# A graph network kernel: eps added on GpSimd, one step's weighted sums on TensorE, a seed for the rich step

## Chip and metric

One core of one Trainium2 chip. The metric is the time of the whole program in microseconds on the device; the median of three runs is shown.

## What is computed

For each of 32 graphs with 256 nodes and 128 features (x) and a sparse weighted adjacency (some 2% of the entries, and always the diagonal):

```python
m_j = x @ W1[:D]                       # of the neighbour
m_i = x @ W1[D:]                       # of the node itself ("own")
pre = m_j[:, None, :, :] + m_i[:, :, None, :] + b1
msg = gelu(layernorm(pre, g1, be1))
agg = einsum('bijo,bij->bio', msg, adjacency)
upd = layernorm(concat([x, agg], -1) @ W2 + b2, g2, be2)
out = layernorm(x + upd)               # the last one without gamma and beta
```

## The kernel before

The kernel does the messages only for neighbours with weights that are not zero. Each node's first 6 neighbours are ranked 0 to 5 ("levels"); nodes with more are "rich" and are collected in one extra tile of up to 128 rows. A graph n has four steps: step 0 takes levels 0 and 1, step 1 levels 2 and 3, step 2 levels 4 and 5, each for both halves of 128 nodes (4 tiles of 128x128, "slots"), and step 3 takes 3 slots of the rich nodes. Each step has its own PSUM bank `pre` and its own buffer of each kind.

The life of a step is this. VectorE makes onehot matrices out of ranks (L855, for step 3 L851). ScalarE writes the nodes' own part into the bank as a seed (L585); in step 3 TensorE does that instead, with a product of the selection and the own part that is broadcast over three slots (L458). TensorE adds the neighbours' rows, whose table is kept in three bf16 parts, by matmuls with the onehots (gather, L469). ScalarE squares each slot and sums it up (L597; each of these is an instruction and a read of the accumulator), and adds eps (L601). GpSimd raises to the power -0.5 (rsqrt, L682). VectorE multiplies by it and gamma (norm_slot, L871), TensorE adds beta (shift, L477), ScalarE does the gelu (L607) and VectorE multiplies each slot with its weights and sums it into `agg`, for step 3 into `agg_r` (acc_slot, L892 and L895).

The steps of one graph are staggered. In iteration i of a graph each engine does the gather and the squares of step i, the norm of step i - 2, the shift and the gelu of step i - 3 and the sums of step i - 4, so that the last ones belong to the graph before. ScalarE begins the iteration with the gelu, then the seed of step i + 1, then the squares of step i. Into the iterations is laid the rest, in an order written out by hand for each engine: for the next graphs the transfers, the mask (L723), its transposition, ranks (L356 to L358), the keys and codes of the weights (L628, L746, L756), the table (L366 to L376, L573 to L578) and the selection of rich nodes (L429, L434, copies L556 and L562); for the graph two before, the transposition of agg on TensorE in iteration 0 (transpose_agg, L500 for `agg_r`, L502 for `agg`), its copy (L634), the update's product in iteration 1 (L508 to L512), its squares (L641), eps (L645) and power (L688), the scaled update in iteration 2 (L665), and on GpSimd the three residual operations (L699, L702, L706). For the graph three before come the moments (L913, L919), eps (L650) and power (L713), and the output a graph later (L926, L657).

All engines run through this for graphs in pairs in a loop, with the first and the last graphs written out. All order between engines is by semaphores with counted values; a queue waits at its next instruction. A general path for inputs that don't fit is there behind a flag (general_pass) and isn't run with these data.

## Time and profile before

| | us |
|---|---|
| median of 3 runs | 529.87 (528.54 to 530.36) |
| the profiled execution, its time | 527.56 |
| its span, first to last instruction | 525.5 |
| busy in it: PE, DVE, ACT, POOL | 450.0, 481.1, 478.9, 259.8 |

TensorE's granted clock is at its full level (1.00) in all stretches up to 510 us. PE is TensorE, PEld its weight loads, DVE VectorE, ACT ScalarE, POOL GpSimd. In the views by order of time a row has its start in us from the span's start, its length in us, the engine, the line, the operation, the tiles written and read with shapes, how often it stands there in a row, and in brackets the time for which the engine was idle before it, with what ended that. The length of an instruction overlaps with the next one's; what it holds the queue for is the distance of two starts.

### The profile page before, as it was taken

The numbers are of one execution on the slowest core, as the hardware profiler recorded it, in microseconds if no ns is written. First come the engines' busy times: TensorE is split into PE (matmuls) and PEld (weight loads), VectorE is DVE, ScalarE is ACT, GpSimd is POOL, SyncE is SP. The second block draws the span as 40 slices with busy tenths as digits, with TensorE's granted clock in tenths as the row PEclk, the third lists the DMA queues.
The fourth block names the chain that finished last, engine by engine and source line by source line (L and its number), as shares of the span: only waits on it lengthen the run. The fifth ranks groups of instructions, "written<-read, shape, count | busy, mean of one in ns | idle before, by whom it ended". The sixth has DMA issues, their size and how long they took to land. (4 is left out here: it accounts for less than half of the span.)

```text
span 525.5 us, 19119 instructions
## 1 busy us (share of the span) xinstructions
PE 450.0 (86%) x5191; PEld 373.4 (71%) x5191; DVE 481.1 (92%) x2056; ACT 478.9 (91%) x2050; POOL 259.8 (49%) x319
## 2 busy tenths in 40 slices
PE   0388999999999999999999999999999999998851
PEld 0277887777878777777787777777787777787730
DVE  1659999999999999999999999999999999999981
ACT  0269999999999999999999999999999999999962
POOL 3012355554455564544554655445546555455563
PEclk9999999999999999999999999999999999999995
DMA  4011021122121111222211111222111111211101
GB/s 107 3 52 49 26 52 49 45 62 60 60 60 41 43 56 40 60 60 60 60 50 39 50 40 60 60 60 60 50 40 50 41 59 60 60 51 32 32 22 34
DMA packets 36765, 26.17 MB, mean 50 GB/s; under 512 B 2688, under 2 KB 36736, under 8 KB 36736
## 3 DMA queue, kind: packets, MB, share of 16 engines
q1 hardware_dynamic: 36736, 25.83, 17.1%
q8 instruction: 12, 0.20, 0.1%
q14 instruction: 17, 0.14, 0.1%
HBM read 21.63 MB, written 4.19 MB: 49 GB/s over the span
## 5 line engine op out<-in xcount | busy, mean ns | idle before, releaser
L682 POOL TENSOR_TENSOR rstd<-var,minus_half 128x4 f32<-128x4 f32 (+1 forms) x128 | 149.6, 1169 | 136.1 <-ACT var L601 136.1
L469 PEld LDWEIGHTS pre<-tab,onehot 128*128 128x128 bf16 x2880 | 169.8, 98 | 40.3 <-ACT pre L585 18.0
L469 PE MATMUL pre<-tab,onehot 128*128 128x128 bf16 x2880 | 182.7, 220 | 11.5 <-ACT pre L585 11.5
L871 DVE SCALAR_TENSOR_TENSOR pre<-pre,rstd,g1o 128x128 f32<-128x128 f32 x480 | 135.3, 348 | 2.2 <-issue 2.1
L597 ACT ACTIVATE squares<-pre 128x128 bf16<-128x128 f32 x480 | 128.6, 301 | 1.0 <-PE pre L469 0.9
L597 ACT ACTIVATION_READ_ACCUMULATOR squares<-pre 128x1 f32 x480 | 111.7, 233 | 0.0
L895 DVE SCALAR_TENSOR_TENSOR agg<-msg,wgt,agg 128x128 f32<-128x128 f32 x320 | 91.4, 342 | 0.0
L607 ACT ACTIVATE msg<-pre 128x512 f32<-128x512 f32 (+1 forms) x128 | 73.9, 578 | 0.2 <-PE pre L477 0.2
L458 PE MATMUL pre<-own,sel 128*128 128x384 f32 x128 | 49.0, 506 | 15.9 <-DVE onehot L855 12.6
L585 ACT COPY pre<-own 128x512 f32<-128x512 f32 x96 | 59.6, 621 | 0.4
L699 POOL TENSOR_TENSOR y<-upd,g2o 128x256 f32<-128x256 f32 x32 | 23.5, 735 | 70.0 <-issue 32.0
L855 DVE TENSOR_SCALAR onehot<-rank_t 128x512 bf16<-128x512 bf16 x192 | 53.2, 319 | 0.0
L477 PE MATMUL pre<-bias_rows,ones 128*128 128x512 bf16 (+1 forms) x128 | 46.9, 367 | 0.7 <-DVE pre L871 0.4
L706 POOL TENSOR_TENSOR y<-y,x_sb 128x256 f32<-128x256 f32 x32 | 23.3, 727 | 47.3 <-DVE agg L895 47.1
L458 PEld LDWEIGHTS pre<-own,sel 128*128 128x128 f32 x128 | 21.7, 189 | 34.1 <-DVE onehot L851 14.7
L601 ACT ACTIVATE var<-ssq,eps_o 128x4 f32<-128x4 f32 (+1 forms) x128 | 38.0, 297 | 4.2
L841 DVE SCALAR_TENSOR_TENSOR chosen<-rich_ps,own_rank,adj_r 128x256 f32<-128x256 f32 x96 | 41.0, 477 | 0.0
L434 PE MATMUL rich_ps<-adj_sb,sel 128*128 128x256 f32 x128 | 34.6, 393 | 0.0
L369 PE MATMUL tab_ps<-w1c,xt_sb 128*128 128x256 f32 x128 | 33.8, 387 | 0.0
L657 ACT ACTIVATE y_out<-y,shift,rstd 128x128 f32<-128x128 f32 x64 | 28.9, 521 | 3.3 <-DVE shift L926 3.3
L746 DVE SCALAR_TENSOR_TENSOR key_f<-adj_sb,payload,code 128x512 int32<-128x512 int32 x32 | 23.8, 745 | 6.8 <-ACT code L628 6.8
L688 POOL TENSOR_TENSOR rstd<-veps,minus_half 128x2 f32<-128x2 f32 x32 | 25.7, 804 | 4.8 <-ACT veps L645 4.6
(167 smaller groups left out, 1053.1 us busy)
## 6 DMA issues: line engine op xcount, KB each, us to landing
adj_sb<-in_adj SPq DMA_DIRECT2D x32, 256.0 KB, 2.7
xt_sb<-in_xt SPq DMA_DIRECT2D x32, 128.0 KB, 2.4
xt_late<-in_xt SPq DMA_DIRECT2D x32, 128.0 KB, 2.1
x_sb<-in_x SPq DMA_DIRECT2D x32, 128.0 KB, 2.3
out<-y_out SPq DMA_DIRECT2D x32, 128.0 KB, 1.8
w<-in_L_gnn_W SPq DMA_DIRECT2D x2, 128.0 KB, 2.3
bias<-in_L_gnn_b SPq DMA_DIRECT2D x2, 64.0 KB, 3.7
bias<-in_L_gnn_be SPq DMA_DIRECT2D x1, 64.0 KB, 4.3
```

Source lines behind the costliest of these rows:

```text
L458: pe.matmul(pre[T.bank][:, 0:T.kn, :], sel32[:, G.par, h, :], own[:, G.par, h, :].unsqueeze(1).to_broadcast([P, T.kn, O]), start=(h == 0), ...
L469: last = pe.matmul(pre[T.bank][:, q, :], pick, tab[:, G.par, part, jb, 0:O], start=False, stop=(jb == NH - 1 and part == 2), skip_group_ch ...
L477: pe.matmul(pre[T.bank][:, 0:T.kn, :], ones[:, :], bias_rows[:, 2, :].unsqueeze(1).to_broadcast([P, T.kn, O]), start=False, stop=True, ski ...
L585: nc.scalar.copy(pre[T.bank][:, :, :].rearrange("p (k h) o -> p k h o", h=NH), own[:, G.par].unsqueeze(1).to_broadcast([P, 2, NH, O])).the ...
L597: last = nc.scalar.activation(squares[:, T.buf, q, :], pre[T.bank][:, q, :], ACT.Square, accum_out=ssq[:, T.buf, q:q + 1])
L601: nc.scalar.activation(var1[:, T.buf, 0:kn], ssq[:, T.buf, 0:kn], ACT.Identity, bias=eps_o[:, 0:1]).then_inc(var_done, 1)
L607: nc.scalar.activation(msg[:, T.buf, 0:kn, :], pre[T.bank][:, 0:kn, :], ACT.Gelu).then_inc(gelu_done, 1)
L682: pool.tensor_tensor(rstd[:, T.buf, 0:kn], var1[:, T.buf, 0:kn], minus_half[:, 0:kn], ALU.pow).then_inc(rstd_done, 1)
L841: last = dve.scalar_tensor_tensor(chosen[:, G.par, q, :], rich_ps[:, 1, :], own_rank[:, q:q + 1], adj_r[:, :], ALU.is_equal, ALU.mult, acc ...
L855: last = dve.tensor_scalar(onehot_f[:, T.buf, q], rank_t[:, G.par], float(k - N), None, ALU.is_equal)
L871: ins = dve.scalar_tensor_tensor(pre[T.bank][:, q, :], pre[T.bank][:, q, :], rstd[:, T.buf, q:q + 1], g1o[:, :], ALU.mult, ALU.mult)
L895: ins = dve.scalar_tensor_tensor(a, msg[:, T.buf, q, :], w, a, ALU.mult, ALU.add)
```

## The change

It has four parts.

- The three kinds of adds of eps (L601, L645, L650) leave ScalarE. GpSimd does each of them as an add of two tiles just before its power, with a wait between the two.
- The sums of step 2 (levels 4 and 5) leave VectorE. GpSimd makes for each of the two levels a diagonal matrix of the nodes' weights for both halves (`make_diagonal`, 128x256 fp32), and `transpose_agg` adds four fp32 matmuls, the messages of step 2 by these diagonals, into the same PSUM tile.
- The own part of the rich step: TensorE makes it once (`rich_own`, two fp32 matmuls of 128 columns, after the gather of step 2) and ScalarE seeds three slots with it, after the squares of step 2. The broadcast product in `gather` goes.
- GpSimd's order: both first residual operations in iteration 2, the diagonals in iterations 1 and 3, and waits (`dve_step`) on VectorE's progress before them. In iteration 2 that wait is for the onehots and no longer for sums.

```diff
--- before.py
+++ after.py
...
 S = len(LEVELS)
...
+SUMMED = 2
 NBUF = S
...
     ALU, ACT, AX = mybir.AluOpType, mybir.ActivationFunctionType, mybir.AxisListType
-    KTOT = (S - 1) * BASE_TILES + RICH_SLOTS
+    KTOT = (S - 2) * BASE_TILES + RICH_SLOTS
 
...
         agg_t = sb("agg_t", [P, NH, P])
+        diag = sb("diag", [P, 2, 2, NH, P])
 
...
         seed_done = sem("seed_done")
+        own_r_psd = sem("own_r_psd")
         hi_done = sem("hi_done")
...
         acc_done = sem("acc_done")
+        diag_done = sem("diag_done")
         aggt_ps = sem("aggt_ps")
...
             wait(pe, wgtr_done, G.n - 1)
+            wait(pe, seed_done, S * (G.n - 1))
             for jb in range(NH):
...
 
+        def rich_own(G):
...
+            pe = nc.tensor
+            pe.wait_ge(rankr_done, G.n)
+            pe.wait_ge(sel32_done, G.n)
+            pe.wait_ge(own_done, G.n)
+            for h in range(NH):
+                last = pe.matmul(rich_ps[:, 0, 0:O], sel32[:, G.par, h, :], own[:, G.par, h, :], start=(h == 0), stop=(h == NH - 1))
+            last.then_inc(own_r_psd, 1)
...
         def gather(G, T):
...
             pe.wait_ge(tab_done, G.n)
-            if T.levels is None:
-                wait(pe, gelu_done, T.s - T.bank_back + 1)
-                pe.wait_ge(sel32_done, G.n)
-                for h in range(NH):
-                    pe.matmul(pre[T.bank][:, 0:T.kn, :], sel32[:, G.par, h, :], own[:, G.par, h, :].unsqueeze(1).to_broadcast([P, T.kn, O]),
-                              start=(h == 0), stop=False, skip_group_check=True)
-            else:
-                pe.wait_ge(seed_done, (S - 1) * (G.n - 1) + T.bank + 1)
+            pe.wait_ge(seed_done, T.s + 1)
             for q in range(T.kn):
...
             nc.tensor.wait_ge(tab_done, G.n)
-            nc.tensor.wait_ge(seed_done, T.s - B + 1)
+            nc.tensor.wait_ge(seed_done, T.s + 1)
             for q in range(T.kn):
...
                 nc.tensor.matmul(end_ps[:, 0, :, :], agg_r[:, :], sel_t[:, G.par], start=True, stop=False, skip_group_check=True)
+                nc.tensor.wait_ge(gelu_done, S * (G.n - 1) + SUMMED + 1)
+                nc.tensor.wait_ge(diag_done, 2 * G.n)
+                for a in range(2):
+                    for h in range(NH):
+                        nc.tensor.matmul(end_ps[:, 0, h, :], msg[:, SUMMED, a * NH + h, :], diag[:, G.par, a, h, :], start=False, stop=False,
+                                         skip_group_check=True)
             for h in range(NH):
...
             wait(nc.scalar, gelu_done, T.s - T.bank_back + 1)
-            nc.scalar.copy(pre[T.bank][:, :, :].rearrange("p (k h) o -> p k h o", h=NH),
-                           own[:, G.par].unsqueeze(1).to_broadcast([P, 2, NH, O])).then_inc(seed_done, 1)
+            if T.levels is None:
+                nc.scalar.wait_ge(own_r_psd, G.n)
+                nc.scalar.copy(pre[T.bank][:, 0:T.kn, :], rich_ps[:, 0, 0:O].unsqueeze(1).to_broadcast([P, T.kn, O])).then_inc(seed_done, 1)
+            else:
+                nc.scalar.copy(pre[T.bank][:, :, :].rearrange("p (k h) o -> p k h o", h=NH),
+                               own[:, G.par].unsqueeze(1).to_broadcast([P, 2, NH, O])).then_inc(seed_done, 1)
 
...
             nc.scalar.wait_ge(pre_done, T.s + 1)
-            wait(nc.scalar, rstd_done, T.s - T.back + 1)
+            wait(nc.scalar, var_done, T.s - T.back + 1)
             for q in range(T.kn):
...
             last.then_inc(ssq_done, 1)
-            nc.scalar.wait_ge(ssq_done, T.s + 1)
-            kn = T.kn
-            nc.scalar.activation(var1[:, T.buf, 0:kn], ssq[:, T.buf, 0:kn], ACT.Identity, bias=eps_o[:, 0:1]).then_inc(var_done, 1)
...
-        def gelu(T, acc_free):
...
+        def gelu(T, read, free):
             nc.scalar.wait_ge(shift_done, T.s + 1)
-            wait(nc.scalar, acc_done, acc_free)
+            wait(nc.scalar, read, free)
             kn = T.kn
...
             act.wait_ge(upd_ps, G.n)
+            wait(act, veps_done, G.n - 1)
             for h in range(NH):
...
             last.then_inc(ssq2_done, 1)
-            act.wait_ge(ssq2_done, G.n)
-            wait(act, rstd2_done, G.n - 1)
-            act.activation(veps[:, :], ssq2[:, :], ACT.Identity, bias=eps_o[:, 0:1]).then_inc(veps_done, 1)
...
-        def out_var(G):
-            nc.scalar.wait_ge(mom3_done, G.n)
-            wait(nc.scalar, rstd3_done, G.n - 1)
-            nc.scalar.activation(veps3[:, :], moments3[:, :, 1], ACT.Identity, bias=eps[:, 0:1]).then_inc(veps3_done, 1)
 
...
             kn = T.kn
+            pool.wait_ge(ssq_done, T.s + 1)
+            pool.tensor_tensor(var1[:, T.buf, 0:kn], ssq[:, T.buf, 0:kn], eps_o[:, 0:kn], ALU.add).then_inc(var_done, 1)
             pool.wait_ge(var_done, T.s + 1)
...
             pool = nc.gpsimd
+            pool.wait_ge(ssq2_done, G.n)
+            pool.tensor_tensor(veps[:, :], ssq2[:, :], eps_o[:, 0:NH], ALU.add).then_inc(veps_done, 1)
             pool.wait_ge(veps_done, G.n)
...
 
-        def residual(G, part, at=0):
+        def residual(G, part, at=acc_done, count=0):
 
...
                 return v[:, :].unsqueeze(1).to_broadcast([P, NH, O])
-            wait(pool, acc_done, at)
+            wait(pool, at, count)
             if part == 0:
...
 
+        def make_diagonal(G, a, at_dve):
+            pool = nc.gpsimd
+            wait(pool, *at_dve)
+            pool.wait_ge(wgt_done, G.n)
+            wait(pool, aggt_ps, G.n - 2)
+            k = LEVELS[SUMMED][a]
+            pool.tensor_tensor(diag[:, G.par, a], ident32[:, :].unsqueeze(1).to_broadcast([P, NH, P]),
+                               wgt[:, G.par, :, k:k + 1].to_broadcast([P, NH, P]), ALU.mult).then_inc(diag_done, 1)
...
         def rstd_out(G):
             pool = nc.gpsimd
+            pool.wait_ge(mom3_done, G.n)
+            pool.tensor_tensor(veps3[:, :], moments3[:, :, 1], eps[:, 0:NH], ALU.add).then_inc(veps3_done, 1)
             pool.wait_ge(veps3_done, G.n)
...
             wait(dve, acc_done, a_free)
+            wait(dve, diag_done, 2 * (G.n - 2))
             dve.scalar_tensor_tensor(wgt[:, G.par, :, 0:8], top_f[:, :, :], 0.0, weight_i[:, :, :].bitcast(fp32),
...
             dve.wait_ge(rankr_done, G.n)
+            dve.wait_ge(seed_done, S * G.n)
             wait(dve, acc_done, a_free)
...
             kn = RICH_SLOTS if LEVELS[i] is None else BASE_TILES
-            return graph(g, c), Step(n * S + i, n * KTOT + i * BASE_TILES, i, S, i, S, LEVELS[i], kn)
+            return graph(g, c), Step(n * S + i, n * KTOT + min(i, SUMMED) * BASE_TILES, i, S, i, S, LEVELS[i], kn)
 
...
                     gather(*step(g, c, i))
+                if i == 2 and there(g, c):
+                    rich_own(graph(g, c))
                 if i == 0 and there(g, c + 1):
...
                 if there(g, c, i - 3):
-                    T = step(g, c, i - 3)[1]
-                    gelu(T, T.a - KTOT + T.kn)
+                    G, T = step(g, c, i - 3)
+                    if T.bank == SUMMED:
+                        gelu(T, aggt_ps, G.n - 1)
+                    else:
+                        gelu(T, acc_done, T.a - KTOT + T.kn)
 
...
                     square(step(g, c, i)[1])
+                if there(g, c, i + 1) and i + 1 == S - 1:
+                    seed(*step(g, c, i + 1))
                 if i == 0 and there(g, c):
...
                     update_square(graph(g, c - 2))
-                if i == 2 and there(g, c - 3):
-                    out_var(graph(g, c - 3))
                 if i == 2 and there(g, c + 1):
...
 
-        def accs_before(g, c, i):
...
-            if isinstance(g, int) and 2 * g + c + (i - 5) // S < 0:
-                return 0
-            if not there(g, c, i - 5):
-                return B * KTOT
-            T = step(g, c, i - 5)[1]
-            return T.a + T.kn
+        def dve_step(g, c, i):
...
+            if i == SUMMED:
+                return onehot_done, S * (2 * g + c + 1) if there(g, c) else S * B
+            if isinstance(g, int) and 2 * g + c - 1 < 0:
+                return acc_done, 0
+            if not there(g, c - 1):
+                return acc_done, B * KTOT
+            T = step(g, c - 1, i)[1]
+            return acc_done, T.a + T.kn
 
...
                 if i == 0 and there(g, c - 3):
-                    residual(graph(g, c - 3), 2, accs_before(g, c, i + 1))
+                    residual(graph(g, c - 3), 2, *dve_step(g, c, i))
+                if i == 1 and there(g, c - 1):
+                    make_diagonal(graph(g, c - 1), 1, dve_step(g, c, i))
                 if i == 2 and there(g, c - 2):
-                    residual(graph(g, c - 2), 0, accs_before(g, c, i + 1))
-                if i == 3 and there(g, c - 2):
-                    residual(graph(g, c - 2), 1, accs_before(g, c, i + 1))
+                    residual(graph(g, c - 2), 0, *dve_step(g, c, i))
+                    residual(graph(g, c - 2), 1)
+                if i == 3 and there(g, c):
+                    make_diagonal(graph(g, c), 0, dve_step(g, c, i))
                 if there(g, c, i):
...
                         make_onehot(*step(g, c, i + ahead))
-                if there(g, c, i - 4):
+                if i != SUMMED and there(g, c, i - 4):
                     G, T = step(g, c, i - 4)
...
                         if i == 3 and q == 0 and there(g, c + 1):
-                            keep_weights(graph(g, c + 1), KTOT * (2 * g + c - 1) + (S - 1) * BASE_TILES)
+                            keep_weights(graph(g, c + 1), KTOT * (2 * g + c - 1) + SUMMED * BASE_TILES)
                 elif i == 3 and there(g, c + 1):
-                    keep_weights(graph(g, c + 1), KTOT * (2 * g + c - 1) + (S - 1) * BASE_TILES)
+                    keep_weights(graph(g, c + 1), KTOT * (2 * g + c - 1) + SUMMED * BASE_TILES)
                 if i == 1 and there(g, c + 1):
...
                         square(T)
-                        gelu(T, T.a - GEN_SLOTS + T.kn)
+                        gelu(T, acc_done, T.a - GEN_SLOTS + T.kn)
             copy_agg_t(G)
...
             update_norm(G)
-            out_var(G)
             out_norm(G)
...
             last.then_inc(own_psd, 1)
-            for bank in range(S - 1):
+            for bank in range(S):
                 last = pe.matmul(pre[bank][:, :, :], ident[:, :], ones[:, :].unsqueeze(1).to_broadcast([P, 4, O]), start=True, stop=True)
...
```

## Rows read from the trace of the kernel before

**Rows 1.** a 30 us stretch: busy us of PE, PEld, DVE, ACT, POOL
```profile
240.00:270.00 30.00, 27.76 (x327) 23.17 (x326) 29.49 (x127) 29.67 (x130) 16.03 (x19) 1.00 0.19 52
```

**Rows 2.** L366, which runs once for each graph (view by line)
```profile
L366 PE MATMUL tab_ps<-bias_rows,ones x32: 269/270/372, 25.2 to 476.6; 128*128 128x256 bf16 x32
```

**Rows 3.** ScalarE in order of time, one graph (start us, length us)
```profile
255.78 0.40 ACT L634 COPY agg_t<-turn_ps 128x256 f32<-128x256 f32 x1
...
259.03 0.30 ACT L601 ACTIVATE var<-ssq,eps_o 128x4 f32<-128x4 f32 x1
...
260.62 0.47 ACT L607 ACTIVATE msg<-pre 128x384 f32<-128x384 f32 x1
260.99 0.27 ACT L597 ACTIVATE squares<-pre 128x128 bf16<-128x128 f32 x1
261.14 0.20 ACT L597 ACTIVATION_READ_ACCUMULATOR squares<-pre 128x1 f32 x1
261.24 0.28 ACT L597 ACTIVATE squares<-pre 128x128 bf16<-128x128 f32 x1
...
261.89 0.23 ACT L597 ACTIVATION_READ_ACCUMULATOR squares<-pre 128x1 f32 x1
...
262.36 0.28 ACT L650 ACTIVATE veps<-moments,eps 128x2 f32<-128x2 f32 x1
262.54 0.35 ACT L578 CAST tab<-tab_ps 128x256 bf16<-128x256 f32 x1
...
263.32 0.64 ACT L665 ACTIVATE upd<-turn_ps,rstd 128x128 f32<-128x128 f32 x2
...
264.60 0.63 ACT L585 COPY pre<-own 128x512 f32<-128x512 f32 x1
```

**Rows 4.** TensorE in order of time, the same graph
```profile
250.32 1.51 PE L469 MATMUL pre<-tab,onehot 128*128 128x128 bf16 x24 [0.44 <-ACT pre L585]
252.13 0.27 PE L366 MATMUL tab_ps<-bias_rows,ones 128*128 128x256 bf16 x1 [0.29 <-ACT code L628]
...
254.67 0.61 PE L502 MATMUL turn_ps<-ident,agg 128*128 128x128 f32 x4
255.12 0.38 PE L477 MATMUL pre<-bias_rows,ones 128*128 128x512 bf16 x1
...
258.56 1.50 PE L469 MATMUL pre<-tab,onehot 128*128 128x128 bf16 x24
259.91 0.28 PE L376 MATMUL tab_ps<-tab,minus_ident 128*128 128x256 bf16 x1
...
261.34 1.53 PE L458 MATMUL pre<-own,sel 128*128 128x384 f32 x4 [0.51 <-DVE onehot L855]
...
265.29 0.29 PE L469 MATMUL pre<-tab,onehot 128*128 128x128 bf16 x2 [0.29 <-ACT pre L585]
```

**Rows 5.** VectorE in order of time, the same graph
```profile
261.24 1.13 DVE L895 SCALAR_TENSOR_TENSOR agg<-msg,wgt,agg 128x128 f32<-128x128 f32 x4
262.29 1.12 DVE L871 SCALAR_TENSOR_TENSOR pre<-pre,rstd,g1o 128x128 f32<-128x128 f32 x4
```

**Rows 6.** GpSimd in order of time, the same graph
```profile
259.48 1.88 POOL L682 TENSOR_TENSOR rstd<-var,minus_half 128x4 f32<-128x4 f32 x1 [3.11 <-ACT var L601]
261.09 0.79 POOL L688 TENSOR_TENSOR rstd<-veps,minus_half 128x2 f32<-128x2 f32 x1
```

**Rows 7.** GpSimd's groups by shape (count, busy us, mean ns, idle before)
```profile
L682 POOL TENSOR_TENSOR rstd<-var,minus_half 128x3 f32<-128x3 f32 x32 | 27.6, 862 | 5.6 <-ACT var L601 5.6
...
L713 POOL TENSOR_TENSOR rstd<-veps,minus_half 128x2 f32<-128x2 f32 x32 | 22.2, 694 | 1.2 <-ACT veps L650 1.2
...
L1252 POOL MEMSET over<- 128x14 f32 x1 | 0.1, 110 | 0.0
```

**Rows 8.** GpSimd at the end of the span
```profile
517.74 0.72 POOL L702 TENSOR_TENSOR y<-y,be2b 128x256 f32<-128x256 f32 x1
518.60 0.72 POOL L706 TENSOR_TENSOR y<-y,x_sb 128x256 f32<-128x256 f32 x1
```

## The prediction

> **What bounds the kernel now.** I read the busy table by stretches first. Of 30 us in the middle of the run ScalarE is busy 29.67, VectorE 29.49, TensorE 27.76 and GpSimd 16.03 [rows 1]; the other stretches from 90 to 450 us read the same. The graphs form a pipeline with one fixed rhythm: the gather of step 0 starts at 250.32 and again at 265.29 [rows 4], so a graph costs 14.97 us. The view by line says how often that counts: L366 runs once for each graph, 32 times between 25.2 and 476.6 [rows 2], which is 31 distances or 451.4 us, 30.2 times 14.97. The first distances are shorter while the pipeline fills, so I count 29 full periods.
>
> The reader is to see in ScalarE's order of time that no row carries an idle mark [rows 3]: it never waits for another engine there, and is the bound. The 0.33 us of the stretch in which it is not busy lie in front of the small adds of eps, five for each graph, each of which waits for a result of ScalarE itself or of VectorE. TensorE shows three waits in a graph: for the seed (L585), for the codes (L628), and before L458 [rows 4]. So TensorE follows ScalarE, and VectorE has a quarter of a microsecond to spare for each graph.
>
> **What the change takes from each engine.** *ScalarE.* After the last square of a step its accumulator is read at 261.89, and the next instruction that is not L601 starts at 262.36, 0.47 later [rows 3]. Where no L601 stands between, such a read holds the queue for 0.10 (261.14 to 261.24). So an add of eps costs 0.37, its wait included, four times for each graph: 1.48. L645 is the same kind behind the same wait: 0.37 more. L650 has its operand long before and costs 262.54 - 262.36 = 0.18. Together 2.03 away. The new seed of step 3 (128x384, out of PSUM) is not in the trace. The nearest row is the gelu of the same 128x384, which holds the queue for 260.99 - 260.62 = 0.37; the dearest is the full 0.63 of the seed of 128x512 at 264.60 [rows 3]. I take 0.40, near the row of equal size. ScalarE's own work falls to 14.97 - 2.03 + 0.40 = 13.34.
>
> *VectorE* loses the four sums of step 2 in each graph: 262.29 - 261.24 = 1.05 [rows 5]. It comes to 13.92. The changed seed removes nothing there.
>
> *TensorE.* The fp32 product with a broadcast own part (L458) goes, 1.53 us long [rows 4], some 1.4 of the queue. The small product that replaces it (rich_own) has two fp32 matmuls of 128 columns; L502 is a pair of that kind and holds TensorE for 255.12 - 254.67 = 0.45 [rows 4]. The four matmuls by the diagonals are two such pairs: 0.90. In sum nothing, but in place a great deal: L458 stood at step 3, behind a wait, while the 0.90 is put into the end of step 0.
>
> *GpSimd* gets four adds for the steps, one for the update, one for the output, and two products of 128x256. A product of that size takes 0.72 [rows 8]. The add of 128x4 is not in the trace. The power of 3 columns takes 0.862 and that of 2 columns 0.694 [rows 7], so a column costs 0.17 and none would cost 0.36; an instruction of the same length without two inputs, the memset of 14 columns, takes 0.11 [rows 7]; an upper end is the 0.72. I take 0.35. The power must wait for the add before it on the same engine. L706 waits so for L702: 518.60 - (517.74 + 0.72) = 0.14 [rows 8]. So an add costs 0.49 on the way to a power, 2.9 for the six, 1.44 for the two products, and GpSimd goes from 8.0 to about 12.4 of its 14.97 for each graph.
>
> By sums alone VectorE would bind at 13.92. It is not the sums that decide.
>
> **The loop that the change lays bare.** ScalarE's order is fixed: squares of step 2, (now) the seed of step 3, three copies, L665, the gelu, the selection's copy, the seed of step 0 of the next graph. The gather of step 0 waits for this seed. TensorE's order is fixed too: gather 0, tables, rich products, transposition of agg, all of step 1, gather 2; and the squares of step 2 wait for that. So TensorE's stretch from gather 0 to the end of gather 2 and ScalarE's stretch from the squares of step 2 to the seed of step 0 lie one after the other, whatever the other engines do. The period can't be under their sum.
>
> - TensorE's stretch now: 250.32 to 258.56 + 1.50 = 260.06 is 9.74 [rows 4]. It holds a wait: a gather of 24 holds the queue 259.91 - 258.56 = 1.35, so L366 could start at 251.67 and starts at 252.13, 0.46 late, waiting for L628. Between the seed of step 0 and L628 stands one L601, which goes: 0.37 of the wait goes with it. 9.37. With the diagonals' 0.90: 10.27.
> - ScalarE's stretch now: 260.99 to 265.29, the start of the gather that the seed releases, is 4.30 [rows 3, 4]. Less L601 (0.37) and L650 (0.18), plus the new seed (0.40): 4.15.
> - Before: 9.74 + 4.30 = 14.04, under 14.97, which is why it does not show. After: 10.27 + 4.15 = 14.42, over 13.34 and over 13.92.
>
> So both will wait for each other, and the period falls by 14.97 - 14.42 = 0.55. Other closed ways are shorter: through the copy of the transposed agg (L634), which moves back by the 0.90 as well, I get 14.1: it starts 5.5 after gather 0 (worked out below), and behind it ScalarE has 265.29 - 255.78 = 9.51 [rows 3, 4] less three prices of 0.37 and one of 0.18, plus 0.40, which is 8.6.
>
> 29 periods of 0.55 are 16.0; filling and emptying the pipeline I give 1.0, since there the adds go too but the chain at the end only moves them to another engine. 17.0 from the profiled execution's own 527.56 is 510.6. The median of the runs shown is 2.3 above that execution; the forecast is 512.9. That no change can be told from before within 0.3% means 1.6 us here.
>
> **Covers and waits.** The rich seed waits for rich_own, and behind it in ScalarE's queue stand the three copies and L665. rich_own follows gather 2 directly and is done 0.45 later, while ScalarE has 1.0 of squares to do: free. GpSimd's product for level 4 or 5 has its input long before and is needed a graph later. Its new place in the queue matters more: both residual steps now stand before the power of step 2, which becomes ready about 3.1 us after L665 (0.73, 0.14 + 0.72, 0.35, 0.14 + 1.03). VectorE needs it for its next step 0. With 13.92 of work in 14.42 it has 0.5 to give, which covers this as I count it.
>
> **GpSimd in step 1** is the closest second. L665 needs rstd2, which now needs, one after another on GpSimd, add and power of step 1 and add and power of the update. From the start of L634 to the end of the squares of step 1 are 259.03 - 255.78 = 3.25 [rows 3]. In the new frame (gather 0 at 0) agg is transposed at 10.27 - (260.06 - 255.12) + 0.16 = 5.5, squares 1 end at 8.75, GpSimd starts 0.15 later as at 259.48 [rows 3, 6]. The power of step 1 takes 1.88 at that place, not 1.03, and that of the update 0.79 [rows 6]. 8.90 + 0.49 + 1.88 + 0.49 + 0.79 = 12.55 for rstd2. L665 is due at 10.27 + (263.32 - 260.99) - 0.55 + 0.40 = 12.45, and the gather of the next graph comes 265.29 - 263.32 = 1.97 after it: 14.52. A tie with the forecast, within its error. The row shows 1.88 beside 1.03 for one operation, while VectorE works on its wide adjacency tiles; why, the trace doesn't say. The Trainium skill (GPSIMD Engine Reference, section Specifications) has that GpSimd shares its SBUF interfaces with VectorE and contends with instructions that read two SBUF inputs; by this rule the added work would stretch too, which speaks against this change. At two stretched pieces of 0.4 more each that would be rstd2 at 13.35 and a time above the one before, the last rival below.
>
> **The rivals.**
> - *The loop holds, 14.3 to 14.7* (the forecast): 0.60. Its own range is 509 to 520: at 14.33, with the cheapest seed and no wait left at L366, 29 x 0.64 + 1 = 19.6 are saved; at 14.65, with the dearest seed, 10.3.
> - *VectorE binds* (no such loop, or the fp32 pairs run faster behind each other than L502): 13.92, 1.05 less for each graph, 29 x 1.05 + 1 = 31.5: 498. For it speaks that VectorE is fuller than TensorE [rows 1]; against it, that the loop is of measured pieces. 0.10.
> - *GpSimd's chain binds mildly:* adds at 0.5 to 0.55, or stretched. rstd2 at about 12.9, period 14.85, 29 x 0.12 + 1 = 4.5 less: 525. 0.15.
> - *Slower, by the same chain alone.* From rstd2 at 13.0 (period 14.97) it decides against the change: that is, from 0.45 more in two adds and two waits, or 0.58 an add. At the upper bound of 0.72 an add the gather comes at 12.55 + 0.74 + 1.97 = 15.26, 29 x 0.29 = 8 more: 538. For it speaks the stretched 1.88 [rows 6], against it the 0.36 that the powers leave for an operation without columns [rows 7]. 0.15, of which a third ends within 0.3%.
>
> So faster 0.60 + 0.10 + 0.15 = 0.85, same 0.05, slower 0.10. The likeliest is 512.9. The range leaves out most of the second case below and the last above: 505 to 526.
>
> **What the new profile would show.** The right picture: the period between two L366 at 14.4; ScalarE with an idle mark of some tenths at L634 (for TensorE) and at the first square of step 2, together about 1.0; TensorE waiting for L585 at step 0; VectorE waiting about 0.5 for GpSimd at the norms of step 2; GpSimd's adds at 0.35. The prediction is wrong if ScalarE's wait stands at L665 for GpSimd instead (the two last rivals), if VectorE alone is full (the second), or if the period is under 14.3, since then one of the pieces, the 0.90 above all, is mis-sized.

## The result and the profile after

The changed kernel takes 524.86 us (median of 4 runs, 524.61 to 525.31), the one before took 530.12 in the same session (4 runs). The ratio is 0.9906, with a 95% interval of 0.9883 to 0.9930: faster by 5.3 us, where 17 were forecast. The profiled execution took 525.06, its span is 523.3.

First the stretch that the busy table of before was read from [rows 1], in the profile after; behind the length stand the busy us of PE, PEld, DVE, ACT and POOL:

```profile
240.00:270.00 30.00, 27.94 (x351) 24.97 (x348) 29.24 (x123) 28.53 (x124) 23.51 (x36) 1.00 0.18 52
```

No engine is full any more. ScalarE, 29.67 before, is at 28.53, although a graph now comes sooner. That is what a loop looks like: engines that wait for each other in turn. The line that counts graphs (L366 before, now L371), in the view of one source line:

```profile
L371 PE MATMUL tab_ps<-bias_rows,ones x32: 269/270/421, 25.9 to 468.6; 128*128 128x256 bf16 x32
```

From the first to the last it is 442.7 us, 451.4 before [rows 2]. In the steady part the distances alternate between 14.62 and 14.70, so a graph costs 14.66 (14.97 before, 14.42 forecast). Now one graph. TensorE, which answers to [rows 4]:

```profile
247.27 1.50 PE L478 MATMUL pre<-tab,onehot 128*128 128x128 bf16 x24 [0.57 <-ACT pre L604]
248.66 0.27 PE L371 MATMUL tab_ps<-bias_rows,ones 128*128 128x256 bf16 x1
...
251.21 1.05 PE L514 MATMUL turn_ps<-diag,msg 128*128 128x128 f32 x8
252.10 0.61 PE L517 MATMUL turn_ps<-ident,agg 128*128 128x128 f32 x4
...
255.98 1.50 PE L478 MATMUL pre<-tab,onehot 128*128 128x128 bf16 x24
257.32 0.66 PE L462 MATMUL rich_ps<-own,sel 128*128 128x128 f32 x4
...
259.19 1.17 PE L478 MATMUL pre<-tab,onehot 128*128 128x128 bf16 x18 [0.55 <-ACT pre L602]
...
261.94 1.50 PE L478 MATMUL pre<-tab,onehot 128*128 128x128 bf16 x24 [0.37 <-ACT pre L604]
```

ScalarE, which answers to [rows 3]:

```profile
252.74 0.37 ACT L650 COPY agg_t<-turn_ps 128x256 f32<-128x256 f32 x1 [0.57 <-PE turn_ps L517]
...
256.82 0.56 ACT L623 ACTIVATE msg<-pre 128x384 f32<-128x384 f32 x1
257.52 0.28 ACT L616 ACTIVATE squares<-pre 128x128 bf16<-128x128 f32 x1
...
258.54 0.51 ACT L602 COPY pre<-rich_ps 128x384 f32<-128x384 f32 x1
...
259.47 0.42 ACT L583 CAST sel_t<-small_ps 128x256 f32<-128x256 bf16 x1
259.90 0.63 ACT L674 ACTIVATE upd<-turn_ps,rstd 128x128 f32<-128x128 f32 x2
```

And GpSimd, which answers to [rows 6]:

```profile
256.01 0.20 POOL L690 TENSOR_TENSOR var<-ssq,eps_o 128x4 f32<-128x4 f32 x1 [0.18 <-ACT squares L616]
256.37 1.01 POOL L693 TENSOR_TENSOR rstd<-var,minus_half 128x4 f32<-128x4 f32 x1 [0.16 <-POOL var L690]
257.34 0.87 POOL L698 TENSOR_TENSOR veps<-ssq,eps_o 128x2 f32<-128x2 f32 x1
258.29 1.49 POOL L701 TENSOR_TENSOR rstd<-veps,minus_half 128x2 f32<-128x2 f32 x1
```

The reader is to see the loop with both its waits: TensorE stands idle for ScalarE's seed before gather 0 (0.37) and ScalarE for TensorE at the agg copy (0.57) and before the squares of step 2 (257.52, while L623 ends at 257.38 and the gather at 257.48). TensorE's stretch is 257.48 - 247.27 = 10.21, ScalarE's is 261.94 - 257.52 = 4.42. With the hand-over between them that is the 14.66. The diagonals hold TensorE for 252.10 - 251.21 = 0.89 of it. In ScalarE's stretch L674 starts at 259.90; the copy before it holds its queue for 0.26, so it was due at 259.73, and GpSimd's power L701 ends at 258.29 + 1.49 = 259.78: 0.17 late for GpSimd.

A second way is nearly as long, the one through the copy of agg. The copy starts 252.74 - 247.27 = 5.47 after gather 0, and the next gather 0 comes 261.94 - 252.74 = 9.20 later. Of this ScalarE waits some 0.24 before the squares of step 2, since the instruction behind a gelu can start some 0.10 before the gelu's end (L602 is 0.51 long and holds the queue for 258.95 - 258.54 = 0.41). That leaves 5.47 + 8.96 = 14.43, only 0.23 under the 14.66; the prediction had 14.1 for it.

**The ends.** The last L371 comes 8.0 us sooner than the last L366, but the span is only 2.1 shorter: from there to the end it was 48.8 and is 54.7. Three places lose it. TensorE around the last transposition of agg, first before, then after:

```profile
510.01 0.70 PE L500 MATMUL turn_ps<-sel_t,agg_r 128*128 128x256 f32 x2 [3.74 <-DVE agg_r L895]
510.54 0.73 PE L502 MATMUL turn_ps<-ident,agg 128*128 128x128 f32 x4
```

```profile
502.94 1.19 PE L509 MATMUL turn_ps<-sel_t,agg_r 128*128 128x256 f32 x2 [3.21 <-ACT upd L674]
503.92 1.91 PE L514 MATMUL turn_ps<-diag,msg 128*128 128x128 f32 x8
505.63 1.06 PE L517 MATMUL turn_ps<-ident,agg 128*128 128x128 f32 x4
```

The copy of agg started 1.30 after the first of these rows before (511.31), and starts 3.79 after it now (506.73): 2.5 us lost. No other work of TensorE is left that would cover the diagonals there, and the engine is at its lower clock: the view by windows gives a granted clock of 0.50 (1.2 GHz) from 503 to 506, after 2 us in which it was busy for 0.06.

```profile
501.00:503.00 2.00, 0.06 (x1) 0.09 (x1) 0.93 (x4) 0.63 (x2) 1.13 (x4) 0.77 0.03 7
503.00:504.00 1.00, 1.00 (x3) 0.82 (x4) 0.00 (x0) 0.00 (x0) 0.92 (x2) 0.50 0.00 0
504.00:506.00 2.00, 2.00 (x11) 2.00 (x10) 0.53 (x1) 0.00 (x0) 1.92 (x4) 0.50 0.00 0
```

The second place: from the last gather to this transposition it is 1.2 longer, since GpSimd's power of the update stands behind the last diagonal, which waits for VectorE. The third is at the very end. The flag is written 2.83 us before the end of the span before, and 5.24 now: 2.4 lost. After the flag every engine branches over the general path. In the view of waits SyncE's queue waits for TensorE's queue at the end, before and after:

```profile
SPq L72 <- PEq L72: 0.2, 1, 0.2
```

```profile
SPq L74 <- PEq L74: 2.6, 1, 2.6
```

TensorE's own branch record lasts 0.46 us before and 3.96 after.

### The profile page after: what moved, and what is told of

Read it like the earlier page. It is cut to its first block and busy times, and to the rows that moved or that the text cites. A ratio compares the mean times of both kernels' runs of the same rounds, so it can differ in the third digit from the quotient of the medians.

```text
span 523.3 us, 19648 instructions
## 1 busy us (share of the span) xinstructions
PE 445.6 (85%) x5448; PEld 394.3 (75%) x5448; DVE 467.3 (89%) x1928; ACT 450.1 (86%) x1890; POOL 368.0 (70%) x575
## 5 line engine op out<-in xcount | busy, mean ns | idle before, releaser
L693 POOL TENSOR_TENSOR rstd<-var,minus_half 128x4 f32<-128x4 f32 (+1 forms) x128 | 135.0, 1054 | 16.3 <-POOL var L690 12.4
L623 ACT ACTIVATE msg<-pre 128x512 f32<-128x512 f32 (+1 forms) x128 | 76.9, 601 | 0.5 <-PE pre L486 0.5
L881 DVE TENSOR_SCALAR onehot<-rank_t 128x512 bf16<-128x512 bf16 x192 | 61.7, 362 | 0.0
L604 ACT COPY pre<-own 128x512 f32<-128x512 f32 x96 | 59.9, 624 | 0.4
L690 POOL TENSOR_TENSOR var<-ssq,eps_o 128x4 f32<-128x4 f32 (+1 forms) x128 | 27.9, 218 | 44.9 <-ACT squares L616 44.9
L921 DVE SCALAR_TENSOR_TENSOR agg<-msg,wgt,agg 128x128 f32<-128x128 f32 x192 | 54.9, 337 | 0.0
L728 POOL TENSOR_TENSOR diag<-ident,wgt 128x256 f32<-128x256 f32 x64 | 39.5, 617 | 14.8 <-DVE agg L921 12.1
L701 POOL TENSOR_TENSOR rstd<-veps,minus_half 128x2 f32<-128x2 f32 x32 | 44.6, 1395 | 2.5
L514 PEld LDWEIGHTS turn_ps<-diag,msg 128*128 128x128 f32 x256 | 34.5, 196 | 1.8
L514 PE MATMUL turn_ps<-diag,msg 128*128 128x128 f32 x256 | 34.6, 279 | 0.0
L650 ACT COPY agg_t<-turn_ps 128x256 f32<-128x256 f32 x32 | 11.9, 372 | 24.7 <-PE turn_ps L517 24.7
```

The costliest lines, as they stand in the source:

```text
L514: nc.tensor.matmul(end_ps[:, 0, h, :], msg[:, SUMMED, a * NH + h, :], diag[:, G.par, a, h, :], start=False, stop=False, skip_group_check=True)
L604: nc.scalar.copy(pre[T.bank][:, :, :].rearrange("p (k h) o -> p k h o", h=NH), own[:, G.par].unsqueeze(1).to_broadcast([P, 2, NH, O])).the ...
L623: nc.scalar.activation(msg[:, T.buf, 0:kn, :], pre[T.bank][:, 0:kn, :], ACT.Gelu).then_inc(gelu_done, 1)
L693: pool.tensor_tensor(rstd[:, T.buf, 0:kn], var1[:, T.buf, 0:kn], minus_half[:, 0:kn], ALU.pow).then_inc(rstd_done, 1)
L701: pool.tensor_tensor(rstd2[:, :], veps[:, :], minus_half[:, 0:NH], ALU.pow).then_inc(rstd2_done, 1)
L881: last = dve.tensor_scalar(onehot_f[:, T.buf, q], rank_t[:, G.par], float(k - N), None, ALU.is_equal)
```

## Experiments

Session by session the kernel before took 529.21 (runs 1 to 4), 528.67 (5 to 8), 528.13 (9 to 12) and 529.04 (13 to 16). The period is the mean distance of two graphs in the steady part.

**1. no_diag_mm**: the changed kernel without the products by the diagonals, so that levels 4 and 5 are missing from agg.

```diff
-                for a in range(2):
-                    for h in range(NH):
-                        nc.tensor.matmul(end_ps[:, 0, h, :], msg[:, SUMMED, a * NH + h, :], diag[:, G.par, a, h, :], start=False, stop=False,
-                                         skip_group_check=True)
```

> This kernel leaves out the eight matmul rows of the diagonals (levels 4 and 5 are missing from agg); GpSimd still makes the diagonals. Theory 'loop' (the period is TensorE's stretch from gather 0 to gather 2 plus ScalarE's stretch from the squares of step 2 to the seed of step 0): 0.90 goes out of TensorE's stretch, 14.66 would fall to 13.76, and VectorE's own 13.92 binds first: period 13.9 to 14.1, time about 505 to 508. Theory 'GpSimd' (its queue, 78% busy, sets the pace): the queue is unchanged, the period stays within 0.1 of 14.66 and the time falls only by the end, to about 523.

494.18 us, ratio 0.9336 (0.9313 to 0.9358), period 13.65. From 240 to 270 us ScalarE is busy for all 30.00. So 0.89 of TensorE's queue cost 1.01 for each graph: it lay wholly on the loop, and without it ScalarE's own work binds, at 13.65 (13.34 by my count). The theory of GpSimd's queue (523) is out. The time is 11 under the 505 that the theory of the loop gave: VectorE fits under 13.65 too, although I counted 13.92 for it, since I had taken its 0.25 of idle time before as work.

**2. sel_late**

```diff
-                if i == 3 and there(g, c + 1):
-                    copy_sel(graph(g, c + 1))
                 if there(g, c, i + 1) and i + 1 != S - 1:
                     seed(*step(g, c, i + 1))
+                if i == 3 and there(g, c + 1):
+                    copy_sel(graph(g, c + 1))
```

> Nothing is left out; only copy_sel moves from before the seed of the next graph's step 0 to behind it on ScalarE. Theory 'loop': its 0.30 leaves ScalarE's stretch, the period falls from 14.66 to 14.36, the time by 29 x 0.30 = 8.7 to about 516. Theory 'GpSimd', or any theory by sums of work: no work is removed, the period stays 14.66 and the time about 525.

525.19 us (0.9913, 0.9887 to 0.9938), period 14.70. A miss. ScalarE's stretch is 0.27 shorter (4.15), but TensorE's is 0.30 longer (10.45 to 10.53): the copy that left the way to the seed now stands in the way to the codes, and TensorE comes to L371 later for it (in every second graph with an idle mark of 0.20). The loop leaves ScalarE at two places, and this moved the work from the one to the other.

**3 and 4. after_nogen, before_nogen**: the changed kernel and the one before, without the branch and the general path that isn't run.

```diff
+            return
             eng.wait_ge(flag_done, 1)
```

> The changed kernel without the general path behind the flag (never run with these data), so without the load of the flag and the branch over that path. Theory 'exit' (TensorE's branch over the general path took 3.96 us in the changed kernel and 0.46 in the kernel before, and this is 2.4 of the 5.8 us lost at the end): the time falls by about 5 to 520. If the branch is not on the way: by under 2.5.

> The kernel before without the general path. Theory 'exit': the branch was cheap here, so only the load and the barrier's remainder go, some 2.5 us: about 527.5, and the distance to the changed kernel without it is 7 to 8 us, more than the 5.3 of the full kernels. If the branch's cost changes from run to run in either kernel alike: both fall by the same.

521.44 (0.9851, 0.9826 to 0.9875) and 528.40 (0.9981, 0.9968 to 0.9995); flag to end 2.02 and 2.03, where it was 5.24 and 2.83. Without the branch the change is worth 7.0 us, not 5.3; by these medians the difference of 1.7 is hardly more than their intervals allow, and the traces' 2.4 is the firmer number. The end of the program is a cost of the change that has nothing to do with its work.

**5. eps_only**: before, with the three adds of eps on GpSimd alone.

```diff
-            nc.scalar.activation(var1[:, T.buf, 0:kn], ssq[:, T.buf, 0:kn], ACT.Identity, bias=eps_o[:, 0:1]).then_inc(var_done, 1)
...
+            pool.wait_ge(ssq_done, T.s + 1)
+            pool.tensor_tensor(var1[:, T.buf, 0:kn], ssq[:, T.buf, 0:kn], eps_o[:, 0:kn], ALU.add).then_inc(var_done, 1)
```

> The kernel before with only the first part of the change: the adds of eps on GpSimd; sums, seed and orders as before. Theory 'loop and VectorE': ScalarE's work falls to 12.94, the loop of TensorE and ScalarE (no diagonals in it) is at 13.1, so VectorE, busy 14.72 of 14.97, binds: period 14.72, 29 x 0.25 = 7 less, 522 to 523; that is no worse than the whole change (524.9). If the adds on GpSimd cost the loop more than they give: period over 14.9.

514.94 us (0.9747, 0.9729 to 0.9764), period 14.575. This one part is worth 13.7 us, more than twice the whole change, and about twice what I expected of it. VectorE is full here (29.67 of 30) and is the bound, at 14.58. The branch takes 0.45.

**6. veps_act**: after, with the update's add of eps back on ScalarE.

```diff
+            act.activation(veps[:, :], ssq2[:, :], ACT.Identity, bias=eps_o[:, 0:1]).then_inc(veps_done, 1)
...
-            pool.tensor_tensor(veps[:, :], ssq2[:, :], eps_o[:, 0:NH], ALU.add).then_inc(veps_done, 1)
```

> The changed kernel with one add of eps, that of the update (L645 of before), back on ScalarE. Theory 'GpSimd holds 0.17 in the loop' (L674 starts at 259.90 behind GpSimd's power and could start at 259.73): the period falls from 14.66 to 14.49, about 5 us, to 520. If ScalarE's queue is what counts, its 0.37 more make it slower: 14.66 to 14.8, 525 to 529.

522.90 (0.9898, 0.9879 to 0.9918), period 14.63. In the steady part next to nothing, and neither theory holds (14.49 or 14.8). The wait of 0.17 is gone: L676 follows the copy before it by 0.26. But the add stands between the copy of agg and the squares of step 2, on the second way: 14.43 - 0.17 + 0.37 (the price of such an add in the prediction) = 14.63, which is what was measured.

**7. x2**: 6, and `copy_sel_t` between gelu and seed of iteration 3, `copy_sel` behind the codes, `degrees` behind the rank product.

```diff
-                if i == 3 and there(g, c + 1):
-                    copy_sel(graph(g, c + 1))
+                if i == 3 and there(g, c):
+                    copy_sel_t(graph(g, c))
                 if there(g, c, i + 1) and i + 1 != S - 1:
                     seed(*step(g, c, i + 1))
...
-                if i == 2 and there(g, c):
-                    copy_sel_t(graph(g, c))
...
+                if i == 3 and there(g, c + 1):
+                    copy_sel(graph(g, c + 1))
```

> As veps_act, and on ScalarE the copy of the transposed selection moves between the gelu and the seed of step 0 of the next graph, the copy of the selection behind the codes (L644), so that 0.26 to 0.30 leave ScalarE's stretch on both of its ways, the one to gather 0 and the one through the codes to L371 that kept the gain in sel_late; degrees stands behind the rank product on TensorE. No work is left out. Theory 'loop with two ends': period 14.49 - 0.28 = 14.2, time 512. Theory 'sums of work': no change against veps_act.

518.25 (0.9805, 0.9778 to 0.9833), period 14.505. About half of what was expected. In every second graph the way through the copy of agg is left: 5.50 from gather 0 to the copy, 8.85 from there to the next gather 0, 14.35. In the others the second piece is 9.19, and in every second graph VectorE waits 0.52 for GpSimd's power; that the one makes the other I have not shown.

**8. x5**: 7, and the counting products and the numbering of rich nodes one iteration later.

```diff
+                if i == 2 and there(g, c + 1):
+                    count_rich(graph(g, c + 1))
...
                 if i == 1 and there(g, c + 1):
-                    count_rich(graph(g, c + 1))
```

> As x2, and the small counting products (0.28) move on TensorE from before gather 2 to behind it, VectorE's numbering and selection behind the onehots of step 3. No work is left out. Theory 'loop': 0.28 leaves TensorE's stretch: period 13.95, time about 504.5. By sums of work it stays as x2.

583.05 (1.1024, 1.1006 to 1.1043), distances of 16.9 in most graphs and 15.7 to 15.9 in some, 16.65 in the mean. A miss, by a new closed way of waits, one of each kind for every graph:

```profile
DVE top_bits L755 <- PE small_ps L417: 57.8, 31, 2.4
PE small_ps L424 <- DVE over L847: 56.9, 31, 1.9
```

VectorE waits in its queue for a product that TensorE now makes later, and TensorE for VectorE's use of the one before.

**9. eps_seed**: after without diagonals (VectorE sums step 2 again, `KTOT` as before); eps, the new seed and GpSimd's new order stay.

```diff
-                if i != SUMMED and there(g, c, i - 4):
+                if there(g, c, i - 4):
```

> The changed kernel without the second part: VectorE sums step 2 as before, no diagonals; eps on GpSimd and the seed of the rich step by ScalarE stay. Theory 'VectorE binds once the adds are gone' (eps_only had a period of 14.57): the seed is off the bound, period 14.57 to 14.6, 515 to 516. If the seed of step 3 is what costs (0.41 in ScalarE's stretch): period up to 15, 525.

544.00 (1.0297, 1.0266 to 1.0328), period 15.62. A miss by 29 us; runs 15 and 16 are about it.

**10. eps_diag**: after without the rich step's seed (the broadcast product L458 is back).

```diff
+            if T.levels is None:
...
+                    pe.matmul(pre[T.bank][:, 0:T.kn, :], sel32[:, G.par, h, :], own[:, G.par, h, :].unsqueeze(1).to_broadcast([P, T.kn, O]),
+                              start=(h == 0), stop=False, skip_group_check=True)
...
-                if i == 2 and there(g, c):
-                    rich_own(graph(g, c))
```

> The changed kernel without the third part: the own part of the rich step comes from the broadcast product in TensorE as before; eps and diagonals stay. Theory 'loop': ScalarE's stretch loses the seed's 0.41 and the 0.17 of waiting, 10.2 + 3.85 = 14.05; TensorE's own work is 13.23 + 0.90 = 14.13 and binds or ties: period 14.15 to 14.25, about 512. If the diagonals themselves make the chain through GpSimd the bound, it stays at 14.6, 524.

523.18 (0.9901, 0.9875 to 0.9927), period 14.67, where 14.15 to 14.25 were expected. ScalarE's queue is 0.41 shorter and nothing is won. The update (L680 here) starts at 244.30 behind GpSimd's power, which ends at 244.19; the copy before it starts at 243.74 and holds the queue for 0.26, so the update is 0.30 late.

```profile
242.10 0.51 POOL L704 TENSOR_TENSOR veps<-ssq,eps_o 128x2 f32<-128x2 f32 x1
242.69 1.50 POOL L707 TENSOR_TENSOR rstd<-veps,minus_half 128x2 f32<-128x2 f32 x1
```

That isn't all of it. TensorE waits for VectorE before the broadcast product and then comes to gather 0 without a wait:

```profile
243.28 1.56 PE L473 MATMUL pre<-own,sel 128*128 128x384 f32 x4 [0.45 <-DVE onehot L882]
...
246.65 1.50 PE L484 MATMUL pre<-tab,onehot 128*128 128x128 bf16 x24
```

So ScalarE's seed no longer holds gather 0, and the closed way now runs through VectorE, which waits 0.30 for GpSimd at the norms of step 2. Which pieces close it was not worked out.

**11. eps_one**: 10, with a diagonal for level 5 only; VectorE sums level 4. The whole computation is done.

```diff
-                for a in range(2):
+                for a in range(1, 2):
...
-                    for q in range(T.kn):
+                    for q in range(NH if i == SUMMED else T.kn):
```

> As eps_diag, but only level 5 is summed by diagonals (two fp32 matmuls, one product on GpSimd), level 4 on VectorE as before. Nothing is left out. Theory 'loop': TensorE's own work 13.7, loop 13.6, VectorE 14.57 - 0.52 = 14.05 binds: period 14.05 to 14.1, about 501. Theory 'any diagonal costs more than its sum': over 515.

510.45 (0.9676, 0.9640 to 0.9713), period 14.30, branch 0.45. The fastest version of the study that computes everything, though 9 us over the 501 expected. Half of the diagonals (0.45 less in TensorE) is worth 0.37 for each graph against run 10. VectorE is nearly full again (29.56 of 30 us): its work is 14.09 of the 14.30, near the 14.05 that I had counted, and I had given it no idle time.

**12. after_pad**: after, with 32 matmuls behind the branch that never run.

```diff
+                if eng is nc.tensor:
+                    for _ in range(32):
+                        eng.matmul(end_ps[:, 0, 0, :], ones[:, :], upto[:, :], start=True, stop=True)
```

> The changed kernel with 32 matmuls added to TensorE's code behind the branch, in the general path that isn't run, so that only the place at which the branch lands moves by 64 instructions. Theory 'exit': the branch's duration depends on where the landing place lies, so it may fall from 3.96 to under 0.5 (then 2.4 us less, 522.5) or stay; the period stays 14.66 in any case. If it takes another value than these two, the place matters in another way.

524.30 (0.9915, 0.9886 to 0.9944), branch 4.09: a landing place that lies this much further on changes nothing. Other distances were not tried.

**13 and 14. upd_first, diag_upd_first**: after, and run 10, with GpSimd's add and power of the update ahead of those of step 1.

```diff
+                if i == 1 and there(g, c - 2):
+                    rstd_update(graph(g, c - 2))
                 if there(g, c, i):
                     rsqrt(step(g, c, i)[1])
-                if i == 1 and there(g, c - 2):
-                    rstd_update(graph(g, c - 2))
```

> The changed kernel, with GpSimd's add and power of the update ahead of the add and power of step 1 (nothing else moved). Theory (the loop through TensorE and ScalarE, 14.49 by its pieces, is stretched by 0.17 because L674 waits for rstd2): rstd2 comes about 1.0 earlier, L674 starts when the copies are done, the period falls from 14.66 to about 14.5, about 5 us less than the changed kernel: 520. The power of step 1 then ends near the start of VectorE's norms, so up to 0.1 may come back. Rival (L674's wait is filled by other work, the 4.42 is ScalarE's own): no change, 524 to 525, with the wait simply moving to the selection's copy or the seed.

> The version with both diagonals and eps on GpSimd but without the seed for step 3 (523.18, period 14.67), with the update's add and power ahead of those of step 1 on GpSimd. Theory (with no seed in ScalarE's queue, GpSimd's chain of step 1 and the update binds there, 0.34 at the update's normalisation): the period falls by 0.3, to about 14.35, and the time by 9: 514. Rival (the loop through TensorE and ScalarE alone is 14.65 also without the seed): 522 to 524, no change.

525.52 (0.9935, 0.9918 to 0.9952), period 14.70, and 532.90 (1.0070, 1.0048 to 1.0092), period 15.06. In upd_first ScalarE's stretch from the squares of step 2 to the seed's start shrinks from 261.19 - 257.52 = 3.67 to 261.10 - 257.60 = 3.50, the 0.17 of the theory. But VectorE now waits for the power of step 1, and through it the shift and the gather behind it in TensorE's queue:

```profile
260.74 1.13 DVE L897 SCALAR_TENSOR_TENSOR pre<-pre,rstd,g1o 128x128 f32<-128x128 f32 x4 [1.25 <-POOL rstd L693]
```

```profile
261.93 0.39 PE L486 MATMUL pre<-bias_rows,ones 128*128 128x512 bf16 x1 [0.74 <-DVE pre L897]
262.22 1.50 PE L478 MATMUL pre<-tab,onehot 128*128 128x128 bf16 x24
```

GpSimd's four operations of step 1 have two users, and neither has room for the other to go first. In diag_upd_first the same wait is up to 1.92.

**15 and 16. seed_order, eps_order**: run 9 with GpSimd's residual steps in their places of before, and run 5 with them in the new places.

```diff
-            if i == SUMMED:
-                return onehot_done, S * (2 * g + c + 1) if there(g, c) else S * B
...
                 if i == 2 and there(g, c - 2):
                     residual(graph(g, c - 2), 0, *dve_step(g, c, i))
-                    residual(graph(g, c - 2), 1)
...
+                if i == 3 and there(g, c - 2):
+                    residual(graph(g, c - 2), 1, *dve_step(g, c, i))
```

> Eps on GpSimd and the seed for step 3, sums of step 2 on VectorE, as in the run that took 544.0, but GpSimd's residual steps back in the places of the kernel before: one in the third iteration and one in the fourth, each behind VectorE's sums. Theory O (the new order of GpSimd collides with VectorE's sums of two inputs, which took 2.15 instead of 1.12): about 515 to 518, the time of eps alone plus little for the seed. Theory S (the seed for step 3 makes it slow, through its place on ScalarE): 540 to 545 as before.

> Eps alone moved to GpSimd (514.94), and in addition only GpSimd's residual steps placed as in the changed kernel: both in the third iteration, behind the onehots, not behind VectorE's sums. Theory O (this order collides with VectorE's sums): slower by several per cent, 535 to 545. Theory S (the seed made it slow): no change, 514 to 516.

517.48 (0.9787, 0.9766 to 0.9808) and 516.85 (0.9768, 0.9747 to 0.9788), both with a period of 14.575. Neither theory holds alone: the seed without the order costs nothing in the period, nor the order without the seed. Only together do they make run 9. VectorE's sums between 234 and 243 us, eps_seed first and then seed_order:

```profile
236.08 2.15 DVE L914 SCALAR_TENSOR_TENSOR agg<-msg,wgt,agg 128x128 f32<-128x128 f32 x4
```

```profile
242.06 1.13 DVE L914 SCALAR_TENSOR_TENSOR agg<-msg,wgt,agg 128x128 f32<-128x128 f32 x4
```

And the two GpSimd operations that run meanwhile in eps_seed:

```profile
236.44 0.85 POOL L706 TENSOR_TENSOR y<-upd,g2o 128x256 f32<-128x256 f32 x1 [1.71 <-ACT upd L668]
237.37 0.72 POOL L709 TENSOR_TENSOR y<-y,be2b 128x256 f32<-128x256 f32 x1
```

From 150 to 450 us the mean of L914's sums in eps_seed is 443 ns, in seed_order 343, at some ten for each graph: 1.0 us for each graph, which is the whole difference of 15.62 - 14.575. My reading is that the seed makes the scaled update later and the order puts both residual steps right behind it, so that they fall on the sums of step 2; the rows above show the two side by side.

## Why the prediction was wrong

**The sum.** The forecast was 16 us from the periods and 1 from filling and emptying. In the traces the graphs gave 8.7 (442.7 for 451.4) and the ends took 6.6 away, which leaves 2.1 of span; the medians differ by 5.3, mainly because the profiled execution of before was 2.6 under its median. So the two terms missed by 7.3 and 7.6. The direction was right, and so was the kind of bound, a loop between TensorE and ScalarE. The time is inside the range of 505 to 526, near its upper end, but the gain is a third of the forecast. The second rival with GpSimd's chain named 525, almost the measured time, by another sum (a period of 14.85 and 1 us won at the ends): that is chance.

**"The loop that the change lays bare", 14.42: right kind, 0.24 too short.** TensorE's stretch came out as forecast (10.21 for 10.27, the diagonals 0.89 for 0.90). Run 1 shows that the diagonals lie on it in full, and run 11 that half of them costs about half. ScalarE's stretch came out at 4.42 for 4.15. 0.17 of it is L674 waiting for GpSimd, as run 13 shows by taking it away; 0.01 is the seed at 0.41, 0.06 the way from the start of L604 to the gather (261.94 - 261.19 = 0.75 for 0.69), and the rest a few hundredths in the squares. From the end of the gather to the squares there are 0.04 more that the sum left out. Run 2 shows the exits: the codes lie as close as the seed. Of the signs that I had named, ScalarE's idle time at the agg copy and at the squares is 0.71 for about 1.0, and VectorE waits 0.30 for GpSimd at the norms of step 2 for about 0.5. And the way through the agg copy was called shorter by 0.3, while it is shorter by 0.23 without any wait in it and took up what run 6 gave.

**"GpSimd in step 1 is the closest second" was in truth part of the first.** I had rstd2 and L665 tied to within 0.1 and still let the tie cost nothing in the forecast; with spreads of this size a tie should be charged the larger of the two and some more. The forecast of rstd2 was 12.55 after gather 0 and it came at 259.78 - 247.27 = 12.51, but by luck: the terms were wrong in opposite ways. The adds are 0.20 and not 0.35, their wait is 0.16 as I had it, but the add of the update took 0.87 and the power behind it 1.49 where 0.79 stood [rows 6]; the power of step 1 took 1.01 where 1.88 stood. The slow operations stand beside the same part of VectorE's order before and after, the top bits, the selections and the onehots (259.31 to 261.24 before, 257.22 to 259.15 now); the change only moved other operations beside it. That VectorE is the cause is not shown. The Trainium skill (GPSIMD Engine Reference, section Specifications) has the two engines share their SBUF interfaces, with contention when a VectorE instruction reads two SBUF inputs or is in a mode of two ports. By that rule the added GpSimd work would stretch, and some of it did. It also names run 9's case, two SBUF inputs; but there VectorE's sums doubled and GpSimd's operations hardly changed (0.85 and 0.72), while in run 16 a residual operation beside the same sums took 1.20 and the sums stayed at 1.13. Which of the two gives way, no run here decides.

**"Filling and emptying the pipeline I give 1.0": the step that failed most, -6.6 for +1.0.** I asked of each edit what covers it in the steady part, and not what covers it when the last graph is alone. There the diagonals have no cover and run at 1.2 GHz (2.5), the power behind the last diagonal is late (1.2), the first L371 comes 0.7 later, and TensorE's branch takes 3.96 for 0.46 (2.4); 0.2 is won between. The first two could be read from the trace of before: TensorE waits there for 3.7 us, and its granted clock falls. The branch could not. Runs 3 and 4 take the path away, and with it the difference between the two kernels from the flag to the end (2.02 and 2.03). The branch is long (3.85 to 4.17) in each kernel that has the matmuls by both diagonals (the changed one, 2, 6, 7, 8, 10, 12, 13, 14) and short (0.36 to 0.46) in the others that have it (the one before, 1, 5, 9, 11, 15, 16). The kernels with both diagonals also have more matmuls ahead of the branch than the others, so the diagonals themselves, the length of TensorE's code or the place of the branch in it can be the reason. Run 12 moved only the landing place, by one distance, and found nothing. What makes the branch long stays open.

**The parts one by one.** *Eps* gives -13.7 alone (run 5), with VectorE as the bound at 14.58. *The seed* adds nothing to the period (run 15) and some 2 us to the time (0.9787 for 0.9747). *The diagonals* take 1.05 from VectorE, which was the bound without them, and put 0.89 into TensorE's stretch of the loop: with eps and without the seed the ratio is 0.9901 (run 10) for 0.9747, so they, with the new order of GpSimd, cost 8 us on top of it. Most of this is at the end: in the traces of runs 5 and 10 the 31 distances give 439.6 and 442.7, and the rest behind the last of them 47.7 and 54.1, with the branch at 0.45 and 4.11. Half of them moves VectorE's bound, leaves the branch short, and gives nearly 4 us on top of eps (run 11, 0.9676). The rival "VectorE binds" at 13.92 was not reached; the rivals with GpSimd's chain had its mechanism right in part (0.17) and its price too high. That the whole would beat before and yet lose to one of its own parts I had not asked.

## What to carry to other kernels

When several engines are all nearly full, add up the closed ways between them before and after, by pieces read from starts in the trace, and do it for each part of a change by itself: the part that relieves the bound (eps, here) may be worth more alone than with the part that loads the next loop. A tie between two ways is a cost, not a free pass: the runs here that took one wait or one piece away or moved it (2, 6, 10, 13) found the next right behind it. And price each edit a second time at the end of the run, where nothing covers it and TensorE has fallen to its lower clock.

## What the runs showed of the hardware

- An untaken path still costs at the end: TensorE's branch over the same general path took 0.36 to 0.46 us in seven kernels and 3.85 to 4.17 in nine others, with no instruction of that path executed. SyncE waits for it before the program ends.
- A GpSimd add of 2 to 4 columns takes 0.20 us and its result is there for the next GpSimd instruction 0.16 later. The same add took up to 0.87, and a power of 2 columns 0.70 to 1.50, by the place at which it falls beside VectorE's work.
- VectorE's sums (two SBUF inputs) took 2.15 us for four instead of 1.12 beside two GpSimd operations of 128x256 (run 9).
- fp32 matmuls of 128 columns: eight rows in 0.89 us at granted clock 1.00, 1.71 (505.63 - 503.92) at 0.50.
